# Order inside a step: scores and their maximum placed earlier in TensorE's and VectorE's step of an attention kernel

**Trace summary.** How to read it: one execution, slowest core, us unless ns; L and a number is a source line. 1 busy time by engine, 2 the same in 40 slices (tenths; PEclk the granted TensorE clock), 3 DMA queues, 4 the chain that set the end, 5 groups by cost and what they waited for, 6 DMA issues and landing times.

```text
span 764.5 us, 13329 instructions
## 1 busy us (share of the span) xinstructions
PE 530.8 (69%) x4314; PEld 246.8 (32%) x4314; DVE 407.0 (53%) x817; ACT 359.6 (47%) x627; POOL 354.1 (46%) x584
## 2 busy tenths in 40 slices
PE   2400989307888887786888889879879875526882
PEld 2300878102232222222322322322222321115782
DVE  3620222207678784696775855876855664441222
ACT  1000445121567665576666565665654773303441
POOL 5620244221445483563664753563644685531432
PEclk9999999665799997999987966988976996556997
DMA  8511564242310122100103201101100000514664
GB/s 228 102 43 35 147 176 133 63 154 93 127 35 6 36 65 94 36 24 13 36 8 112 80 12 36 35 4 36 33 18 5 5 3 5 148 25 131 166 171 140
DMA packets 51178, 53.84 MB, mean 70 GB/s; under 512 B 9733, under 2 KB 36517, under 8 KB 51109
## 3 DMA queue, kind: packets, MB, share of 16 engines
q1 hardware_dynamic: 48356, 47.32, 21.6%
q0 software_dynamic: 2496, 5.13, 2.0%
q10 hardware_dynamic: 256, 0.53, 0.4%
HBM read 34.93 MB, written 18.71 MB: 70 GB/s over the span
## 4 chain that ended last, share of the span: by engine, by line
PE 38%; SPq 17%; DVE 14%; DMA 12%; POOL 6%; ACT 6%; issue 6%; POOLq 0%; ACTq 0%; DVEq 0%
PE sums L960 7%; DVE NM L1197 7%; SPq L277 6%; SPq L1461 5%; PE pair L599 5%; PE pair L610 5%; DMA maxima<-mT 4%; PE pair L915 4%; DVE arena L1224 4%; PE pair L929 4%; PE pair L899 4%; PE sums L973 3%; PE pair L943 2%; DMA stack<-maxima 2%; ACT arena L1080 2%
## 5 line engine op out<-in xcount | busy, mean ns | idle before, releaser
L1197 DVE TENSOR_REDUCE NM<-pair 128x2 f32<-128x1024 f32 (+3 forms) x176 | 196.1, 1123 | 147.5 <-PE pair L915 146.9
L1080 ACT ACTIVATE arena<-pair 128x1024 f32<-128x1024 f32 (+1 forms) x160 | 150.5, 943 | 72.2 <-PE pair L929 70.5
L1329 POOL TENSOR_SCALAR_AFFINE_SELECT arena<-arena 128x512 f32<-128x512 f32 x128 | 90.0, 711 | 132.1 <-ACT arena L1080 102.5
L1224 DVE TENSOR_TENSOR arena<-arena 128x1024 f32<-128x1024 f32 (+1 forms) x96 | 108.3, 1132 | 19.0 <-POOL arena L1344 19.0
L960 PE MATMUL sums<-arena,VE 128*32 128x128 f32 (+3 forms) x1024 | 106.6, 506 | 5.1 <-POOL arena L1329 2.5
L1089 ACT ACTIVATE arena<-pair 128x1024 f32<-128x1024 f32 (+1 forms) x96 | 84.9, 891 | 29.7 <-PE pair L943 24.8
L662 POOL DMA_INDIRECT rows_by_token<-arena,home x46 | 43.9, 955 | 112.0 <-DVE arena L649 106.4
L929 PE MATMUL pair<-stack 54*128 54x128 bf16 (+3 forms) x512 | 73.0, 335 | 28.9 <-DMA stack<-maxima 23.7
L1344 POOL TENSOR_SCALAR_AFFINE_SELECT arena<-arena 128x256 f32<-128x256 f32 (+1 forms) x96 | 66.3, 692 | 51.9 <-ACT arena L1089 51.7
L915 PE MATMUL pair<-stack 48*128 48x128 bf16 (+3 forms) x512 | 73.5, 336 | 18.5 <-DMA stack<-stacks 18.5
L899 PE MATMUL pair<-maskb,identb 128*128 128x128 bf16 (+2 forms) x352 | 63.9, 268 | 25.0 <-DVE NM L1197 22.2
(11 more groups left out here) (181 smaller groups left out, 570.7 us busy)
## 6 DMA issues: line engine op xcount, KB each, us to landing
arena<-in_L_ffn_w_dram SPq DMA_DIRECT2D x46, 256.0 KB, 2.8
stack<-stacks SPq DMA_DIRECT2D x96, 96.0 KB
stacks<-parts SPq DMA_DIRECT2D x12, 384.0 KB, 2.5
stacks<-parts SPq DMA_DIRECT2D x12, 256.0 KB, 2.8
arena<-rows_by_expert SPq DMA_DIRECT2D x46, 64.5 KB, 1.9
arena<-rows_by_token SPq DMA_DIRECT2D x8, 256.0 KB, 3.6
stacks<-parts SPq DMA_DIRECT2D x12, 128.0 KB, 2.5
X<-in_L_attn_x_dram SPq DMA_DIRECT2D x4, 256.0 KB, 3.5
```

What stands on the lines that cost most here:

```text
L1080: a_.activation(of_pars(st, h, len(items)), o[:, :, 0:len(items) * W], ACT.Exp).then_inc(pair_a, 1)
L1197: v.tensor_reduce(NM[:, n % 2].rearrange("p (b g i) -> p b g i", b=2, i=BPB)[:, :, at:at + m, w - 1], pair[:, AT_PAIR["s", g] % 3, :, 0:m ...
L1224: v.tensor_tensor(e1, e1, e2c, ALU.max).then_inc(u_d, 1)
L1329: return pool.affine_select(out=e, in_=e, compare_op=ALU.is_ge, fill=0.0, base=0, pattern=[[0, 4], [1, P]], channel_multiplier=-1)
```

**Timings so far.**

| what | before |
|---|---|
| time, median of 3 runs (lowest to highest) | 775.25 us (760.09 to 776.89) |
| profiled execution: its time / its span | 766.22 us / 764.5 us |
| mean granted TensorE clock | 0.855 |
| TensorE (PE) busy | 530.8 us (69%) |
| VectorE (DVE) busy | 407.0 us (53%) |
| ScalarE (ACT) busy | 359.6 us (47%) |
| GpSimd (POOL) busy | 354.1 us (46%) |
| chain that ended last | PE 38%, SP queue 17%, DVE 14%, DMA 12%, POOL 6%, ACT 6% |

**Task.**

```python
x = x + 0.5 * ffn(layernorm(x))           # 8 experts, the best one per token
x = x + attention(layernorm(x))
x = x + 0.5 * ffn(layernorm(x))

# attention: B=4, T=512, 16 heads of 8
s1 = einsum('bhqd,bhkd->bhqk', q, k1) * SCALE
s2 = einsum('bhqd,bhkd->bhqk', q, k2) * SCALE
s1, s2 = causal-masked with MIN_VAL
attn = softmax(s1) - lam * softmax(s2)
attn = attn / maximum(sum(abs(attn)), 1e-6)
out = einsum('bhqk,bhkd->bhqd', attn, v) @ Wo.T
```

**Modification.** In TensorE's step the scores (`scores_pe`) move from behind the sums and the scaled scores to the place right behind the transposed scores; the list of buffers follows (exp, s, t in place of exp, t, s). In VectorE's step the row maximum (`max_dve`) moves from behind the coefficients and the elementwise maxima (`greater_dve`) to the first place.

```diff
@@ -826,10 +826,10 @@
             for g in range(STEPS):
                 if scores_at(g):
                     count_pair("exp", *scores_at(g))
+                if g < NQ * SLOTS:
+                    PAIRS.append(("s", g))
                 if scaled_at(g):
                     count_pair("t", *scaled_at(g))
-                if g < NQ * SLOTS:
-                    PAIRS.append(("s", g))
@@ -998,12 +998,12 @@
             def step_pe(pe, g):
                 if scores_at(g):
                     scores_t_pe(pe, *scores_at(g))
+                if g < NQ * SLOTS:
+                    scores_pe(pe, g)
                 if sums_at(g):
                     sums_pe(pe, *sums_at(g))
                 if scaled_at(g):
                     scaled_pe(pe, *scaled_at(g))
-                if g < NQ * SLOTS:
-                    scores_pe(pe, g)
@@ -1240,6 +1240,8 @@
             def step_dve(v, g):
+                if g < NQ * SLOTS:
+                    max_dve(v, g)
                 n = quad_at(g, COEF)
                 if n is not None:
                     coef_dve(v, n)
@@ -1247,8 +1249,6 @@
                     n = quad_at(g, U_AT[k])
                     if n is not None:
                         greater_dve(v, n, k)
-                if g < NQ * SLOTS:
-                    max_dve(v, g)
```

**After the run.** Run time went up by 2.1%.

The changed kernel takes 779.66 us (median of 4 runs, 774.58 to 784.45) against 770.0 us (760.09 to 776.89) for the kernel before. The ratio is 1.0211, 95% interval 1.0144 to 1.0278: slower, by about 2%; whether the loss is over or under 2% the interval leaves open. Ratios here leave disturbed executions out, so they need not equal the quotient of the two medians.

A forecast was written before the change was run, and what follows sets the result against it. TensorE was taken as the attention's main limit, with waits for VectorE's maximum and the maxima's DMA. A gain of 13.8 us, bounded by 28 us and discounted to 10 to 11 us, gave 765 us, range 751 to 782.

The forecast's parts named there:

- Where the kernel waits: In the attention TensorE is the main limit, waiting 20.1 us for VectorE's maximum and 23.7 us for the maxima's DMA.
- The step that failed: In VectorE's string in the attention, maximum first frees the buffer one merge earlier: 0.86 us in 16 groups, 13.8 us.
- The 28 us named as the bound: Bound on the attention's gain, from TensorE's waits for VectorE's maximum: 20.1 us times 450/320, 28 us.
- The discount: In the attention, some gain is given back as longer waiting for the maxima's DMA, leaving 10 to 11 us.
- The way to the other side: Attention scores wait for ScalarE's buffer, sums behind: 0.3 us in 64 steps, about 19 us, 794 us; slower, chance 0.14.

**Why the prediction was wrong.**

**The main cause.** In the changed order TensorE issues the scaled scores last in a step, behind the scores and behind the sums, and so right ahead of the next step's transposed scores. With nothing but the sums and the scaled scores exchanged, so that the sums stand last, the changed kernel falls from 1.021 to 0.998 of the time before (763.10 us). Four kernels have the scaled scores last and the others do not, and the two sets part once executions of about the same granted clock are compared. In the table T is transposed scores, S scores, P the sums, U scaled scores. The times are the single executions at a granted clock of 0.860 to 0.863; the waits are those of one profiled execution each, 190 to 650 us; TensorE's idle time is taken from the first to the last turn of the maxima (L1014), which bound the attention.

| TensorE's order in a step | time at that clock, us | ScalarE idle ahead of L1089, for scaled scores | TensorE waiting for L1080 and L1089 | TensorE idle |
|---|---|---|---|---|
| T P U S (before) | 759.71, 762.72, 763.77 | 20.7 | 5.6 | 62.4 |
| T U S P | 765.62 | 8.0 | 17.4 | 69.5 |
| T S U P | 765.46 | 37.3 | 6.4 | 71.7 |
| T S P U (changed) | 774.58 | 56.7 | 13.2 | 77.2 |
| T S P U, VectorE's order as before | 777.42 | 61.8 | 12.9 | 79.5 |
| T S P U, buffer list as before | 777.61 | 61.9 | 12.3 | 80.8 |
| T P S U | 773.79, 777.67 | 56.4 | 5.6 | 77.5 |

The kernel with VectorE's order alone changed has no execution in that range; it took 767.4 us at 0.850 and 761.27 at 0.866.

So the place of the scaled scores at the end of the step is what the slow kernels have in common, and ScalarE's long idle time ahead of them (56 to 62 us, in the others 8 to 37) is its mark. One place in the trace shows how it comes about: ScalarE was idle 1.35 us, worked the scaled scores' exponential from 332.18 to 333.20, began the transposed ones at 333.10 and was done at 334.12, and TensorE's next transposed scores, which need that buffer, started at 334.17. The Trainium skill, "PSUM — Partial Sum Buffer", section "Engine vs sequencer instructions", says that matmuls start and complete in program order and that ScalarE's queue is strictly first in, first out. These rows agree.

**What is not shown** is that this wait for ScalarE is how the time is lost. TensorE waited 13.2 us for ScalarE's two exponentials where it had waited 5.6, but it waited 17.4 in the order T U S P, which loses nothing, and 5.6 in T P S U, which at the same clock is as slow as the changed kernel; there it waited 41.3 us for VectorE's maximum where it had waited 26.4. And of the 13.7 us that the changed kernel is longer than T S U P from the first to the last turn, 5.5 are idle time of TensorE and 8.2 busy time, at a granted clock of 0.89 in place of 0.90. That two products for ScalarE stand side by side is not the harm either, as they do so in T U S P (760.47 us, 0.9929 of before).

**Where the kernel waits.** It was said that in the attention TensorE is the limit with waits for VectorE's maximum (20.1 us in the 320 us read) and for the DMA of the maxima (23.7 us). That reading was right for the kernel before. That the work stays the same was right too: 3090 and 3088 matmuls in the stretch, with TensorE idle 14.8 us more.

**The step that failed.** "The buffer is freed one merge earlier, 0.86 us", times 16 groups, 13.8 us. This term measured zero: with only VectorE's order changed the kernel took 1.0003 of the time before (0.9911 to 1.0096), and in the changed kernel TensorE's wait for the maximum went from 20.1 to 20.6 us. The work of VectorE is a ring: maximum, merge, maximum, merge. Whether a step begins with the one or the other turns the ring by a place. With VectorE's order alone changed, the string of three maxima ahead of TensorE's next mask still had two merges and took 6.40 us where it was 6.21. In the changed kernel most such strings did lose a merge (seven of eleven, 4.31 us in the one read), the others took up to 7.3 us, and none of it reached the time. The 28 us named as the bound had the same flaw: that a wait is there does not say that the change shortens it.

**The discount.** It was expected that part of a gain is given back in the wait for the maxima's DMA. There was no gain to give back. That wait went up instead, from 23.7 to 29.6 us over the attention. How much of this is chance of one execution and how much belongs to the change stays open: it is 21.5 us (T S U P) and 6.4 us (T U S P) in two orders that lose nothing, and 24.4, 29.3 and 15.3 us in the three other kernels with the scaled scores last.

**The way to the other side.** It was named as scores that wait for ScalarE's buffer, since no sums lie between transposed scores and scores, at 794 us: 0.3 us in each of 64 steps, 19 us. That wait measured 4.3 us, in 14 places. The steps were counted wrong as well: the 64 steps without sums had no sums there before the change either, and the steps that lose this cover and have no scaled scores are three of eleven, 48 in all. And the reason was wrong: with the scores kept ahead of the sums and only the scaled scores moved up, the loss is gone. The change was read as "scores move forward", while the other half of the same edit, "scaled scores move to the end", was priced at nothing.

**The range.** The time, 779.66 us, lies within 751 to 782, but as no term of the sum came true, that is no merit of the working; the direction, 765 us against 775.25, does not hold.

What remains open: by their ratios alone, the sums put back ahead of the scores, with the scaled scores still last, gave 1.0091 (0.9992 to 1.0189), and the old buffer list under the changed order 1.0129 (1.001 to 1.0248). That both lose as much as the changed kernel rests on the three executions at about the same clock in the table; the clock itself differs from order to order, and whether the order moves it was not tested. By which wait the late scaled scores cost TensorE its time is open too.

**What to carry to other kernels.**

In a software pipeline that repeats, moving a block to the front of an engine's step first of all turns the ring; ask which neighbours change across the step's end, and price also the block that becomes the last one. Look at the consuming engine's idle time ahead of each of its lines (20.7 to 56.7 us here) rather than at its busy time (80.1 and 79.3 us for the same line), which does not show a product that comes late; but do not take that idle time, or one engine's wait for another, for the price: an order with 17.4 us of waits for ScalarE was as fast as any. Try exchanging neighbours in such an order on its own: here one exchange was worth the whole 2%. And note the granted clock beside every time before small differences are read.

**What the runs showed of the hardware that was not expected.**

A single core's time varies between executions of one kernel by 2% and more: 759.71 to 780.31 us over 13 runs of the kernel before on one chip, and 760.09 to 776.89 over 4 on another occasion. It goes with the granted clock: of the 13, the longest had 0.832 and the shortest 0.860. Ten runs of the order with the sums last (scaled scores ahead of them) stayed within 761.0 to 766.21 us, at clocks of 0.863 to 0.875. That this order keeps the clock up was seen, not tested.
